# Splitting B12 and A21 on chip, and a new order of the first loads, in a two-stage matmul kernel

## The diff under test

B12 is split into its high and low parts in the first batch row, in its own tile. The second half of the tokens of y's first half (A21) is split into the last place of the ring of half rows, instead of the tile of x's split parts. TensorE then does B12's products with float32r matmuls, behind those of B11; the products with A22 stand partly ahead of the others. T4's sum is formed in T1's tile (its unused half), and T1 is rounded later, in the second batch row's stage 2. The loads of the first x: three pieces are issued at once by ScalarE, the fourth by SyncE's queue, behind the first half row. x of the second batch row is loaded when y is split, and its sixth half row when A21 has been used.

```diff
--- before.py
+++ after.py
...
         b_hl, b_raw = sb_two("b_hl", [P, 2, D], F32R, "b_raw", [P, 2, D], F32)
+        ring_at = (nc.sbuf_base + 31) // 32 * 32
         a_hl, a_raw = sb_two("a_hl", [P, RING, 2, HK], F32R, "a_raw", [P, RING, 2, HK], F32)
+
+        a21_hl = nc.alloc_sbuf_tensor_at("a21_hl", [P, 2, KC, P], F32R, offset=ring_at + (RING - 1) * 2 * HK * 4)
...
                 if b == 1:
+                    sp.wait_ge(y_split, OT)
                     sp.wait_ge(a21_split, 1)
-                    sp.wait_ge(b12_used, 1)
                 else:
...
                         sp.wait_ge(half_done, g - RING + 1)
+                        if g == 2 * RING - 1:
+                            sp.wait_ge(a21_used, 1)
                 at = slice(m % 2 * HK, (m % 2 + 1) * HK)
...
-
-            for i in range(4):
-                at = slice(i % 2 * HK // 2, (i % 2 + 1) * HK // 2)
-                sp.dma_start(a_raw[:, i // 2, 1, at],
-                             w_adapt[a_id, 0, :, i * HK // 2:(i + 1) * HK // 2]).then_inc(first_in[i], 16)
-            for m in range(2, 2 * OT):
+            for i in range(2):
+                at = slice(i * HK // 2, (i + 1) * HK // 2)
+                sp.dma_start(a_raw[:, 0, 1, at], w_adapt[a_id, 0, :, at]).then_inc(first_in[i], 16)
+            load_first_x(sp, XP - 1)
+            for m in range(1, 2 * OT):
                 load_a(0, a_id, m)
...
             load_b()
-            for m in range(RING):
+            for m in range(RING - 1):
                 load_a(1, a_id, m)
             load_x(1)
+            load_a(1, a_id, RING - 1)
             a_next = adapter(2)
...
                     act.wait_ge(half_done, b * 2 * OT)
-                    if i == A21:
-                        act.wait_ge(a21_used, 1)
                 elif b > 0:
...
                     g = ring(b, m)
-                    act.wait_ge(a_in[g % RING], 16 * (g // RING + (0 if g % RING < ASIS else 1)))
+                    act.wait_ge(a_in[g % RING], 16 * (g // RING + (0 if g % RING == 0 else 1)))
                 nc.scalar.copy(half_row(b, m, a_hl, early_hl)[:, 0, :],
...
                     nc.scalar.copy(w_hl[op][:, k % KC, 0, :], w_raw[op][:, k % KC, 1, :]).then_inc(w_high, 1)
+                if k < KC:
+                    nc.scalar.copy(w_hl[B12][:, k, 0, :], w_raw[B12][:, k, 1, :]).then_inc(b12_high, 1)
...
                 if op == T4:
-                    act.wait_ge(b12_used, 1)
-                    act.wait_ge(t_sum[T1 - T1], k + 1)
-                    act.wait_ge(t_sum[T3 - T1], k + 1)
-                nc.scalar.copy(w_hl[op][:, k, half_of(op, 0), :],
-                               w_raw[op][:, k, half_of(op, 1), :]).then_inc(t_high[op - T1], 1)
-
-            def high_a21(b):
-                act.wait_ge(half_done, (b + 1) * 2 * OT)
-                act.wait_ge(y_sum, (b + 1) * OT)
-                nc.scalar.copy(s_hl[:, A21, 0], y_of(0, 1)).then_inc(a21_high, 1)
+                    act.wait_ge(a21_used, 1)
+                    nc.scalar.copy(w_hl[T4][:, k, 0, :], w_raw[T1][:, k, 0, :]).then_inc(t_high[T4 - T1], 1)
+                else:
+                    if op == T1:
+                        act.wait_ge(t_split[T4 - T1], k + 1)
+                    nc.scalar.copy(w_hl[op][:, k, 0, :], w_raw[op][:, k, 1, :]).then_inc(t_high[op - T1], 1)
+
+            def high_a21():
+                act.wait_ge(half_done, RING)
+                act.wait_ge(y_sum, KC)
+                nc.scalar.copy(a21_hl[:, 0], y_of(0, 1)).then_inc(a21_high, 1)
...
                             high_w(o - 2)
+                        if o == KC:
+                            high_a21()
                         continue
...
                         high_a(b, m + 1)
-                    if b == PLAIN:
-                        high_t(T1 if o < KC else T4, o % KC)
+                    if b == PLAIN and o < KC:
+                        high_t(T4, o)
             def stage2_first():
-                high_a21(0)
                 for k in range(OT - 2, K):
...
                 high_b()
-                for i in range(XP - 1):
+                for i in range(XP):
                     high_x(1, i)
...
                     high_a(1, m)
-                high_x(1, XP - 1)
                 for k in range(KC):
...
                 snapshot(b, "u2", 1)
+                if b == PLAIN:
+                    for k in range(KC):
+                        high_t(T1, k)
                 if more:
...
-            for i in range(XP // 2):
-                load_first_x(act, i)
-
-            act.wait_ge(x_in[0], 16)
-            for i in range(XP // 2, XP):
+            for i in range(XP - 1):
                 load_first_x(act, i)
...
+            def low_b12(k):
+                dve.wait_ge(b12_high, k + 1)
+                dve.wait_ge(t_sum[T1 - T1], k + 1)
+                dve.wait_ge(t_sum[T3 - T1], k + 1)
+                low(w_hl[B12][:, k, 1, :], w_raw[B12][:, k, 1, :], w_hl[B12][:, k, 0, :]).then_inc(b12_split, 1)
+
...
-            def sums_t(k):
-
-                b21, b22, t1, t2 = (w_raw[op][:, k, 1, :] for op in (B21, B22, T1, T2))
+            def sum_t2(k):
+
                 dve.wait_ge(t_sum[T1 - T1], k + 1)
-                nc.vector.tensor_tensor(t2, b22, t1, ALU.subtract).then_inc(t_sum[T2 - T1], 1)
+                nc.vector.tensor_tensor(w_raw[T2][:, k, 1, :], w_raw[B22][:, k, 1, :], w_raw[T1][:, k, 1, :],
+                                        ALU.subtract).then_inc(t_sum[T2 - T1], 1)
+
+            def sum_t4(k):
+
                 dve.wait_ge(t_sum[T2 - T1], k + 1)
-                nc.vector.tensor_tensor(w_raw[T4][:, k, half_of(T4, 1), :], b21, t2,
+                nc.vector.tensor_tensor(w_raw[T1][:, k, 0, :], w_raw[B21][:, k, 1, :], w_raw[T2][:, k, 1, :],
                                         ALU.subtract).then_inc(t_sum[T4 - T1], 1)
...
                     dve.wait_ge(t_sum[T4 - T1], k + 1)
-                low(w_hl[op][:, k, half_of(op, 1), :], w_raw[op][:, k, half_of(op, 1), :],
-                    w_hl[op][:, k, half_of(op, 0), :]).then_inc(t_split[op - T1], 1)
-
-            def low_a21(b):
-                dve.wait_ge(a21_high, b + 1)
-                low(s_hl[:, A21, 1], y_of(0, 1), s_hl[:, A21, 0]).then_inc(a21_split, 1)
+                raw = w_raw[T1][:, k, 0, :] if op == T4 else w_raw[op][:, k, 1, :]
+                low(w_hl[op][:, k, 1, :], raw, w_hl[op][:, k, 0, :]).then_inc(t_split[op - T1], 1)
+
+            def low_a21():
+                dve.wait_ge(a21_high, 1)
+                low(a21_hl[:, 1], y_of(0, 1), a21_hl[:, 0]).then_inc(a21_split, 1)
...
                             low_w(o - KC + 1)
+                        if o == KC + 1:
+                            low_a21()
                         continue
...
             def stage2_first():
-                sums_t(0)
+
+                sum_t3(1)
+                low_b12(0)
+                sum_t3(2)
+                low_b12(1)
+                sum_t3(3)
+                low_b12(2)
+                sum_t2(0)
+                low_b12(3)
+                sum_t2(1)
+                sum_t4(0)
                 low_w(KC)
-                low_a21(0)
-                for k in range(1, KC):
-                    sum_t3(k)
-                    sums_t(k)
-                    low_w(k + KC)
+                sum_t4(1)
+                sum_t2(2)
+                low_w(KC + 1)
+                sum_t4(2)
+                sum_t2(3)
+                low_w(KC + 2)
+                sum_t4(3)
+                low_w(KC + 3)
                 for i in range(XP - 1):
...
                         if b == 0 and o == 0:
-                            if k % 2 == 0:
+                            if k < KC and k % 2 == 0:
                                 pe.wait_ge(first_in[k // 2], 16)
+                            elif k == KC:
+                                pe.wait_ge(a_in[1], 16)
                             if k % (K // XP) == 0:
...
-
-                for t, bank in ((0, CX), (1, CD)):
-                    if t == 1:
-
-                        pe.wait_ge(y_sum, OT - 2)
-                    for k in range(KC):
-                        if t == 0:
-                            pe.wait_ge(y_sum, k + 1)
-                            pe.wait_ge(w_diag, diagonals(k))
-                        for run in range(2):
-                            last = nc.tensor.matmul(ps[:, bank + run, 0:Q], x_raw[:, k, t * P:(t + 1) * P],
-                                                    w_raw[B12][:, k, 1, run * Q:(run + 1) * Q],
-                                                    start=(k == 0), stop=False)
-                last.then_inc(b12_used, 1)
                 for k in range(KC):
...
                 for k in range(KC):
-                    last = plain(k, s_hl[:, A21], (CB,), (0,), k == 0, False)
+                    plain(k, a21_hl, (CB,), (0,), k == 0, False)
+                for k in range(KC):
+                    pe.wait_ge(b12_split, k + 1)
```

(23 more changed lines are left out.)

## The program it belongs to

```python
def reference(x, adapter_ids, lang_ids, weight, W, Wr, A, B):
    x = x + einsum('bij,bkj->bik', x, weight[adapter_ids])         # one of 16 weights of 1024 x 1024 per row b
    base = einsum('btd,od->bto', x, W)
    logits = einsum('btd,ed->bte', x, Wr) + 5.0 * one_hot(lang_ids, 8)[:, None]
    topw, topi = top_k(logits, 2)
    gates = sum(one_hot(topi, 8) * softmax(topw)[..., None], axis=-2)
    h = einsum('btd,erd->bter', x, A)                               # 8 experts of rank 16
    return x + base + 2.0 * einsum('bter,bte,eor->bto', h, gates, B)
```

## Where the time went without the edit

| | before |
|---|---|
| median of three runs, us | 407.06 (406.38 to 407.25) |
| the profiled execution's own time, us | 406.17 |
| its span in the trace, us | 404.4 |
| PE busy, us | 397.7 (98%) |
| DVE busy, us | 289.9 (72%) |
| ACT busy, us | 177.0 (44%) |
| POOL busy, us | 7.1 (2%) |
| granted TensorE clock | 1.00 |

### Profiler output for the unedited kernel

The page is one execution under the profiler, slowest core; times in us unless marked ns, Lnnn a source line. Parts: engine busy times, 40 slices in busy tenths (PEclk is TensorE's granted clock), DMA queues, the critical chain, the costliest instruction groups (busy, mean ns, idle before and its releaser), DMA issues.

```text
span 404.4 us, 7387 instructions
## 1 busy us (share of the span) xinstructions
PE 397.7 (98%) x2718; PEld 373.9 (92%) x2718; DVE 289.9 (72%) x733; ACT 177.0 (44%) x377; POOL 7.1 (2%) x17
## 2 busy tenths in 40 slices
PE   8899999999999999999999999999999999999997
PEld 3798999999988999889998899989999899988996
DVE  2898956799958876587846777487865877658733
ACT  3846534676415453343614455143641545334420
POOL 0032000000000000000000000000000000000000
PEclk9999999999999999999999999999999999999999
DMA  6995303753057430672208631285304743074002
GB/s 194 401 380 226 105 2 101 260 160 105 2 149 252 122 105 2 219 222 88 97 14 277 203 98 39 79 265 177 106 0 144 246 132 104 3 215 150 0 2 104
DMA packets 32147, 56.08 MB, mean 139 GB/s; under 512 B 3696, under 2 KB 8944, under 8 KB 32112
## 3 DMA queue, kind: packets, MB, share of 16 engines
q1 hardware_dynamic: 31536, 54.58, 41.6%
q10 hardware_dynamic: 576, 1.05, 0.9%
HBM read 47.22 MB, written 8.39 MB: 138 GB/s over the span
## 4 chain that ended last, share of the span: by engine, by line
PE 96%; DMA 2%; DVE 1%; ACT 0%; ACTq 0%; issue 0%
PE ps L931 39%; PE ps L848 22%; PE ps L850 14%; PE ps L880 6%; PE ps L860 5%; PE ps L845 4%; PE ps L846 4%; DMA x_raw<-xT 2%; PE ps L895 2%; PE ps L867 0%; DVE out_sb L706 0%; DVE x_hl L554 0%; ACT x_hl L383 0%; DVE a_hl L554 0%; ACTq L246 0%
## 5 line engine op out<-in xcount | busy, mean ns | idle before, releaser
L848 PE MATMUL ps<-x_hl,a_hl 128*128 128x512 f32 x384 | 133.5, 394 | 0.0
L850 PE MATMUL ps<-x_hl,a_hl 128*128 128x256 f32 x464 | 129.1, 278 | 0.0
L554 DVE TENSOR_TENSOR a_hl<-a_raw,a_hl 128x512 fp32r<-128x512 f32 x116 | 77.6, 687 | 22.6 <-ACT a_hl L391 22.6
L931 PE MATMUL ps<-w_hl,s_hl 128*128 128x290 f32 x672 | 93.6, 298 | 0.0
L931 PEld LDWEIGHTS ps<-w_hl,s_hl 128*128 128x128 f32 x672 | 91.2, 189 | 0.0
L850 PEld LDWEIGHTS ps<-x_hl,a_hl 128*128 128x128 f32 x464 | 87.4, 188 | 0.0
L848 PEld LDWEIGHTS ps<-x_hl,a_hl 128*128 128x128 f32 x384 | 72.0, 188 | 16.6
L391 ACT CAST a_hl<-a_raw 128x512 fp32r<-128x512 f32 x116 | 68.5, 618 | 13.1 <-DMA a_raw<-w_adapt 12.8
L931 PE MATMUL ps<-w_hl,y_hl 128*128 128x290 f32 x504 | 70.5, 298 | 0.0
L931 PEld LDWEIGHTS ps<-w_hl,y_hl 128*128 128x128 f32 x504 | 68.2, 189 | 0.3
L437 ACT COPY out_sb<-ps 128x290 f32<-128x290 f32 x56 | 22.5, 402 | 48.1 <-PE ps L931 48.1
(11 more groups left out here) (73 smaller groups left out, 371.5 us busy)
## 6 DMA issues: line engine op xcount, KB each, us to landing
a_raw<-w_adapt SPq DMA_DIRECT2D x116, 256.0 KB, 3.4
x_raw<-xT SPq DMA_DIRECT2D x28, 256.0 KB, 4.0
out<-out_sb SPq DMA_DIRECT2D x14, 384.0 KB, 4.0
early_raw<-w_adapt SPq DMA_DIRECT2D x10, 256.0 KB, 6.8
w_raw<-w_res SPq DMA_DIRECT2D x8, 290.0 KB, 6.3
out<-out_sb SPq DMA_DIRECT2D x16, 128.0 KB, 3.6
w_raw<-w_res SPq DMA_DIRECT2D x8, 162.0 KB, 6.5
x_raw<-xT ACTq DMA_DIRECT2D x4, 256.0 KB, 4.0
```

The costliest lines, as they stand in the source:

```text
L554: return nc.vector.tensor_tensor(to, raw, high.bitcast(F32), ALU.subtract)
L848: nc.tensor.matmul(bank, a_h, x_hl[:, k, :, :].rearrange("p h n -> p (h n)"), start=(k == 0), stop=False)
L850: last = nc.tensor.matmul(bank[:, 0:TOK], a_l, x_hl[:, k, 0, :], start=False, stop=(k == K - 1))
L931: last = nc.tensor.matmul(ps[:, bank + run, 0:Q], y[:, yl, k, :], w_hl[op][:, k, half_of(op, h), run * Q:(run + 1) * Q], start=(start and ...
```

## On the chip

New time over old: 0.9957, so close to no change.

The kernel with the change takes 404.52 us (median of 13 runs, 403.89 to 406.88), the kernel before 407.06 us (13 runs, 405.67 to 408.99). The ratio of the two is 0.9957, with a 95% interval of 0.9940 to 0.9974: faster by 0.43%, which is 1.75 us (1.1 to 2.4). The two medians alone lie 2.54 us apart; the runs of either kernel scatter over 3 us and more, and the ratio over all of them is the figure that this document goes by.

What follows compares the result with a forecast made beforehand. The prediction took TensorE to bound the kernel, busy for 397.7 of 404.4 us. Its terms, -2.1 for the start, -1.0 for B12 and +0.3 of stall, sum to -2.8 us: 404.3 us, between 403.3 and 405.5.

Steps and rivals of the forecast that it cites:

- The start: TensorE's first rows: the second row could begin at 10.7 instead of 13.21 us; 2.1 of the 2.5 us counted.
- B12: First batch row's stage 2: B12's unsplit products, 7.83 us, become 48 split matmuls of 6.8 us, 1.0 us less.
- I allow 0.3 us of stall: Gates of the first batch row: fewer matmuls between the transposition and its use, costing 0.3 us of stall.
- come some 2 us early: VectorE gains 2.9 us of subtractions in the first batch row; B22's last split still comes some 2 us before its use.
- The sum: Whole kernel: start, B12 and gates' stall together, -2.1 - 1.0 + 0.3 = -2.8 us.
- The feared way to a slower kernel: Second batch row: T1's later rounding and fuller VectorE hold TensorE back 4 us, to 408.2 us; chance of slower 0.04.

## Looking back

### Why the predicted time came, and where its parts were wrong

**The main cause** of the measured gain is the start, that is the new order of the first loads: with it alone, and B12 still unsplit, the kernel took 0.9960 of the time before (0.9942 to 0.9977), with the whole change 0.9957, and with the splits alone, the first loads put back, 0.9996 (0.9970 to 1.0021). The prediction gave 404.3 us; 404.52 us was measured. That the two lie so close is partly luck: seven of the 13 runs took 403.9 to 404.5 us and the other six 405.9 to 406.9, so the median is the slowest of the lower group, while the mean is 405.15 us; and the 0.7 us that B12 was to bring net of its stall cannot be seen in the times.

**The start (2.1 us predicted): right.** TensorE is busy nearly from end to end, 397.7 of 404.4 us, so a wait taken from its first rows is a gain at the end. The profiled executions with the old order began the second row of outputs at 13.21 and 12.77, those with the new one at 10.68, 11.07 and 11.58: 1.9 us on average. In the kernel before, TensorE waited 1.75 us for the fourth piece of x. It was issued at 4.25, only when the first had landed, and its rounding began at 11.21; after, at 7.93. It was not the only late load: in the kernel with the splits alone, which has the old order, it was rounded from 10.64, and the two waits of the first row, 0.94 and 0.93 us, were for weights. The new order also loads the second half row of weights whole instead of in two quarters, and no run tries this apart. Which queue issues the fourth piece did not matter within the spread: issued by ScalarE at once, it was rounded from 7.81. The Trainium skill, page "DMA: Bandwidth & Descriptors", section "Issuing engines are not separate DMA queues", says that transfers started by different engines run on the same 16 DMA engines and interleave; the trace agrees, with 7.81 against 7.93.

**B12 (1.0 us predicted): the work shrank as said, the stage did not in the whole change.** B12's stretch went from 7.61 to 6.48 us. But the first batch row's stage 2 took 30.77 us in the whole change and 30.68 before; with the splits alone, and in the whole change with the fourth piece of x issued by ScalarE, it took 30.17 and 30.16, which leaves 0.5 of the 1.1 us. The Trainium skill, page "FP8 and Floating Point Precision", section "TensorE Precision Notes", counts four passes for a true float32 product. Here one took 7.61/16 = 0.476 us (16 matmuls, 32 records in the trace) and a float32r matmul 6.48/48 = 0.135 us, a ratio of 3.5; three of these take the place of one, so they need 0.85 of its time and not three quarters.

**The step that failed first: "I allow 0.3 us of stall" for the gates.** The gates, the choice of two experts and their weights, are a chain of small operations on VectorE; TensorE transposes its result and multiplies it with B. The stall is 0.7 us: with the gates' chain of the first batch row left out, the part of the stage from the first transposition on took 5.20 us, against 5.90, 5.91 and 5.91 in the three kernels with the splits and the chain. The new order moved two groups of six matmuls ahead of the end of the products that the gates need; between that end and the first product with B stand 24 matmuls now and stood 36 before, which hid the chain. About 2.1 us for each half of the tokens, with 1.13 us for the low part of B between, it now sets the pace from 53.50 to 58.96.

**The second: VectorE's splits "come some 2 us early".** This was reckoned for the last row of B21 and B22 alone, and for it the step was nearly right: 1.9 to 2.2 us early in three other kernels with the same splits (the first loads put back; the gates left out; the fourth piece of x issued by ScalarE), 1.3 in the whole change. The rows ahead of it have less time. The third was 0.9 to 1.2 us early in those three; in the whole change's execution it was ready at 48.19 and TensorE, which had come to it, went on at 48.34. With two shorter waits for rows before it, the stretch ahead of the transposition took 24.87 us there and 24.26 in the three others, whose stage 2 began 0.8 to 2.1 us later: 0.6 us. This is one execution of four, and nothing shows that it is the rule. Where VectorE lost its lead can be read, but was not tried: ScalarE stands 2.38 us for W's first row, which it rounds at 21.71, 0.7 us earlier than before where TensorE is 2.5 us ahead, and behind it wait the last half row's rounding and, on VectorE, everything that follows. In the kernel with the same loads and no gates W's first row was rounded at 21.03.

**The sum** held because the start was its largest term. In the profiled executions, stage 2 is 1.1 us shorter by B12, 0.7 longer by the gates and, in the whole change, 0.6 longer by splits that come late; the three make +0.2, and +0.1 was measured, where -0.7 had been predicted. In these executions B12 is thus worth between nothing and 0.5 us; 0.5 us is 0.12%, less than these times can tell. By the ratio, 1.75 of the predicted 2.8 us came, about the start's share; at the full granted clock alone the loads brought 1.3 us.

**A loss that nobody forecast** follows the stage. Stage 1 of the second batch row took 23.37 us in the whole change and 23.90 with the fourth piece by ScalarE, against 23.04 before: TensorE waits there for splits of half rows of weights, behind one that ScalarE began to round 8.5 and 9.0 us after the batch row's start instead of 7.8. With the splits alone the stage took 23.11, without the gates 23.02; whether the change makes that half row late stays open.

**The feared way to a slower kernel**, 4 us lost by T1's later rounding in the second batch row's stage 2, did not come: this stage took 25.87 us, from 84.99 to 110.86, against 25.85 before.

### What to carry to other kernels

Where one engine is full from end to end, look first for the few waits it has: a changed order of the first loads brought all of the gain that the times show here, for no work at all. When work is taken out of a full engine, ask what it had covered: matmuls between a result and its use hide the chain on another engine, and moving them away gave back 0.7 of the 1.1 us that the cheaper product saved. Look at every hand-over of a pipeline and not only at the last: here the third row had less time than the fourth. Test the parts of a change singly; a good total may come from one of them.

### What the runs showed of the hardware that was not expected

The same first loads landed at different times in different executions: the first half row to be split began its rounding at 9.28, 9.67 and 10.19 us in three kernels with the same order. What TensorE waits for at the start moved with them: its second half row of weights came at 8.62, 9.01 and 9.51. Later rows show it too: in the kernel whose first batch row had no gates, the time from one batch row's stage 2 to the next one's was once 48.74 us (276.63 to 325.37), where it was 48.05 just before (228.58 to 276.63). Several tenths of a microsecond in one execution are therefore no evidence on a change by themselves; the gates' 0.7 us rest on three executions with the chain, within 0.01 us of each other, and one without.
